# Cross-attention with a two-choice router: the router's choice of a tile moved into the next step, its rows turned on TensorE, and GpSimd given two more additions

## The chip, the core and the metric

One core of one Trainium2 chip runs the whole program. A core has TensorE (matrix products), VectorE, ScalarE and GpSimd (element work), SyncE and DMA queues for transfers. The metric is the device time of one execution in microseconds (us), the median of several runs. VectorE is DVE in the rows, ScalarE is ACT, GpSimd is POOL, TensorE is PE (PEld is its weight loads), SyncE is SP.

## What is computed

```
x = x + xattn(ctx, ctx, layernorm(x))        # one head of width 512
    scores = q k^T / sqrt(512); probs = softmax(scores); out = (probs v) Wo + bo
x = x + ffn(layernorm(x))                    # 16 experts, the best two of each token
    g = layernorm(x) @ w_router; top-2 of softmax(g), position of each token in its expert
    (capacity 512), silu(gate) * fc, proj, weighted sum of the two experts
```

`x` is 4096 x 512, the context 3202 x 512, all float32. The kernel keeps float32 accuracy by splitting every operand into two float16 halves, high and low, and multiplying three of the four pairs (`three_passes`).

## The kernel before

Three parts follow each other: `setup` (weights and context, to about 200 us), `attend` (to about 1424 us) and `experts`. The change lies in `attend` alone. It walks over 32 tiles of 128 tokens. The 3202 keys are 25 blocks of 128 and a tail of 2, and scores are held turned, keys on the partitions.

Each engine has a program of its own, a list of steps in a fixed order, and the engines meet only at semaphores. In step t, with "next" meaning tile t+1:

- **TensorE** computes the scores of the next tile in seven chunks of four key blocks (`scores(t+1, c)`, three PSUM buffers), after chunk 0 also the routing positions of tile t-2 (`places`), then the tail's scores, and then probabilities times values of tile t, block by block (`times_values(t)`). Between blocks it turns the running maximum of the next tile (`greatest`, k == 8, waits for `rm_rdy`), spreads it over the partitions (`spread`, k == 10), and computes the router's product for tile t-1 (`logits`, k == 16).
- **ScalarE** copies each chunk of scores to `s_T` (`copied`), takes exponentials in three groups, and makes the high halves of the probabilities in `pT`. Between the copies it makes the high half of the normalised rows of tile t-1 (`rows_high`, behind chunk 2) and of the query of tile t+2 (`query_high`, behind chunk 4).
- **VectorE** begins a step with the output row of tile t-1 (`residual`): it adds the two tail keys' values, scales by `rinv`, adds `xb` (x plus bias) and takes mean and variance. Then it takes running maxima over the chunks (`maximum`, L999), and between them places tile t-2 (`place`), normalises and halves the rows (`normed`, `rows_low`), turns them in 32 x 32 blocks (`row_blocks`, L1067; two DMAs through DRAM finish the turn) and normalises a query. After the last chunk it closes the maximum (`rm`, L1006), spreads it (`m_b`, L1016), subtracts it (L1019), chooses the two experts of tile t-1 (`route`) and makes the low halves of the probabilities (`low`, L1025).
- **GpSimd** in step t does `deviation(t-1)` (a power of -1/2 on one column), `add_bias(t)` (`xb`, L827), `scatter(t-2)` (two indirect DMAs), `deviation_q(t+2)` and then `sums(t+1)`, the row sums of the exponentials: seven additions of up to 512 columns and a closing one (L858 to L863).

So `residual(t)` at the head of step t+1 needs `xb` of tile t, which GpSimd made ahead of its sums in step t.

## Time and profile before

| | |
|---|---|
| median of 3 runs | 1792.59 us (1790.32 to 1793.38) |
| the profiled execution | 1790.13 us, span 1788.4 us |
| TensorE busy | 1611.5 us, 90% |
| VectorE busy | 1248.5 us, 70% |
| GpSimd busy | 744.9 us, 42% |
| ScalarE busy | 589.9 us, 33% |
| mean granted TensorE clock | 0.951 |

A row of the timeline gives start, duration, engine, line, operation, output and inputs, and in brackets how long the engine had been idle and what released it. In a group of one line the duration is the mean, in nanoseconds. Some 1.7 us lie between the span and the execution's own time.

### The profile page before, as it was taken

What the parts mean: (1) busy time and instruction counts of PE and PEld (TensorE: products, weight loads), DVE (VectorE), ACT (ScalarE), POOL (GpSimd) and SP (SyncE); (2) the same over time, 40 slices, a digit from 0 to 9 for tenths busy, and PEclk for the clock granted to TensorE, in tenths of its full rate; (3) what the DMA queues carried; (4) which work ended last, traced back from release to release, by engine and by line L of the source; (5) the groups of instructions that cost most, each with busy time, mean ns of one, the idle gap of its engine ahead of it and who ended that gap; (6) DMA issues with size and microseconds to landing.
All of it is one profiled execution on the core that took longest, in us unless ns stands there. A gap on an engine that the chain in (4) does not pass through costs nothing. (4 is left out here: it accounts for less than half of the span.)

```text
span 1788.4 us, 40760 instructions
## 1 busy us (share of the span) xinstructions
PE 1611.5 (90%) x15565; PEld 1058.9 (59%) x15565; DVE 1248.5 (70%) x2427; ACT 589.9 (33%) x902; POOL 744.9 (42%) x708
## 2 busy tenths in 40 slices
PE   8999989899998999999999899998998369999974
PEld 4444867667766667666776666776665135555430
DVE  4443277888888888888888888888888365555524
ACT  2343233233232332323323233232332025454430
POOL 0100054355443454434544345444455245665540
PEclk9999999999999999999999999999999679999985
DMA  4310112332223322233222322223221268989969
GB/s 153 90 48 7 55 29 66 62 53 47 49 69 59 59 47 47 68 62 59 47 48 70 59 58 47 47 65 64 55 45 37 43 187 186 218 202 217 199 86 375
DMA packets 339922, 155.75 MB, mean 87 GB/s; under 512 B 268642, under 2 KB 285026, under 8 KB 339876
## 3 DMA queue, kind: packets, MB, share of 16 engines
q1 hardware_dynamic: 317424, 111.05, 25.8%
q0 software_dynamic: 16896, 35.42, 10.4%
q10 hardware_dynamic: 5556, 8.66, 1.3%
q8 instruction: 29, 0.48, 0.1%
q14 instruction: 17, 0.14, 0.0%
HBM read 95.04 MB, written 60.06 MB: 87 GB/s over the span
## 5 line engine op out<-in xcount | busy, mean ns | idle before, releaser
L45 PE MATMUL sc<-qt,kT 128*128 128x128 f16 x3100 | 524.5, 219 | 3.8 <-POOL before L821 3.4
L46 PE MATMUL sc<-qt,kT 128*128 128x128 f16 x3100 | 524.4, 219 | 0.0
L47 PE MATMUL sc<-qt,kT 128*128 128x128 f16 x3100 | 524.3, 219 | 0.0
L45 PE MATMUL acc<-vv,pT 128*128 128x512 f16 x800 | 312.7, 391 | 14.3 <-DVE pT L1025 7.8
L46 PE MATMUL acc<-vv,pT 128*128 128x512 f16 x800 | 312.6, 391 | 0.0
L47 PE MATMUL acc<-vv,pT 128*128 128x512 f16 x800 | 312.0, 390 | 0.0
L45 PEld LDWEIGHTS sc<-qt,kT 128*128 128x128 f16 x3100 | 303.6, 98 | 10.4 <-POOL before L821 3.9
L46 PEld LDWEIGHTS sc<-qt,kT 128*128 128x128 f16 x3100 | 303.7, 98 | 3.5
L47 PEld LDWEIGHTS sc<-qt,kT 128*128 128x128 f16 x3100 | 303.7, 98 | 0.0
L858 POOL TENSOR_TENSOR sum<-s_T 128x512 f32<-128x512 f32 x32 | 72.7, 2273 | 378.7 <-ACT s_T L910 378.7
L858 POOL TENSOR_TENSOR sum<-sum,s_T 128x512 f32<-128x512 f32 (+1 forms) x160 | 209.5, 1309 | 31.5 <-issue 16.8
L899 ACT ACTIVATE s_T<-sc 128x512 f32<-128x512 f32 (+1 forms) x224 | 115.3, 541 | 130.4 <-PE sc L47 130.2
L999 DVE TENSOR_TENSOR rm<-rm,s_T 128x512 f32<-128x512 f32 (+1 forms) x160 | 100.5, 628 | 62.5 <-ACT s_T L899 44.7
L1477 POOL DMA_INDIRECT y_dram<-o_sb,sidx x64 | 102.5, 1601 | 99.0 <-ACT o_sb L1520 83.3
L1025 DVE TENSOR_TENSOR pT<-s_T,pT 128x1024 f16<-128x1024 f32 (+1 forms) x96 | 141.0, 1517 | 3.2 <-ACT pT L919 3.2
L910 ACT ACTIVATE s_T<-s_T,e_bias 128x1024 f32<-128x1024 f32 (+1 forms) x96 | 112.8, 1180 | 88.2 <-DVE s_T L1019 88.2
L45 PEld LDWEIGHTS acc<-vv,pT 128*128 128x128 f16 x800 | 84.5, 106 | 94.1 <-issue 14.0
L47 PEld LDWEIGHTS acc<-vv,pT 128*128 128x128 f16 x800 | 80.1, 100 | 100.8 <-issue 11.1
L46 PEld LDWEIGHTS acc<-vv,pT 128*128 128x128 f16 x800 | 79.9, 100 | 80.8 <-issue 5.3
L1019 DVE TENSOR_TENSOR s_T<-s_T,m_b 128x1024 f32<-128x1024 f32 (+1 forms) x96 | 116.1, 1265 | 2.9
L919 ACT ACTIVATE pT<-s_T 128x1024 f16<-128x1024 f32 (+1 forms) x96 | 103.4, 1077 | 1.9 <-PE acc L47 1.9
L844 POOL DMA_INDIRECT tbl_dram<-tok,idx x64 | 73.7, 1151 | 36.7 <-issue 36.7
(292 smaller groups left out, 2849.7 us busy)
## 6 DMA issues: line engine op xcount, KB each, us to landing
xq<-in_x_dram SPq DMA_DIRECT2D x32, 256.0 KB, 2.9
x_in<-in_x_dram SPq DMA_DIRECT2D x32, 256.0 KB, 2.8
raw_g<-in_L_ffn_w_gate_dram SPq DMA_DIRECT2D x16, 512.0 KB
raw_f<-in_L_ffn_w_fc_dram SPq DMA_DIRECT2D x16, 512.0 KB
raw_p<-in_L_ffn_w_proj_dram SPq DMA_DIRECT2D x16, 512.0 KB
y_dram<-x SPq DMA_DIRECT2D x32, 256.0 KB
rows_dram<-row SPq DMA_DIRECT2D x32, 256.0 KB
blocks_r<-row_bl SPq DMA_DIRECT2D x32, 256.0 KB, 2.0
```

What stands on the lines that cost most here:

```text
L45: pe.matmul(out, s_hi, m_hi, start=first, stop=False)
L46: pe.matmul(out, s_hi, m_lo, start=False, stop=False)
L47: return pe.matmul(out, s_lo, m_hi, start=False, stop=last)
L844: pool.indirect_dma_start(tbl_dram, bass.IndirectOffsetOnAxis(ap=idx[:, k:k + 1], axis=0), tok[:, k, :], None, bounds_check=2 * E * CAP - ...
L858: pool.tensor_tensor(sum4[:, 0:b - a, :], before_it, s_T[h][:, a:b, :], ALU.add)
L899: act.activation(s_T[h][:, a:b, :].rearrange("p k c -> p (k c)"), sc[c % 3][:, 0:(b - a) * P], ACT.Copy).then_inc(sc_cp, 1)
L910: act.activation(s_T[h][:, a:b, :], s_T[h][:, a:b, :], ACT.Exp, bias=e_bias[:], scale=SM / (XN_S * CTX_S)).then_inc(ex_rdy, 1)
L919: act.activation(pT[:, 0, a:b, :], s_T[h][:, a:b, :], ACT.Copy).then_inc(p_hi, 1)
L999: dve.tensor_tensor(rm[:, 0:b - a, :], so_far, s_T[h][:, a:b, :], ALU.max)
L1019: dve.tensor_tensor(s_T[h][:, a:b, :], s_T[h][:, a:b, :], m_b[:].unsqueeze(1).to_broadcast([P, b - a, P]), ALU.subtract).then_inc(sub_rdy, 1)
L1025: dve.tensor_tensor(pT[:, 1, a:b, :], s_T[h][:, a:b, :], pT[:, 0, a:b, :], ALU.subtract).then_inc(p_lo, 1)
L1477: pool.indirect_dma_start(y_dram, bass.IndirectOffsetOnAxis(ap=sidx[:, e, j:j + 1], axis=0), o_sb[:, e % 2, j, :], None, bounds_check=Y_LA ...
```

## The change

Six things move, all inside `attend`:

1. `route(t-2)` runs at the head of VectorE's step t, behind `residual`, instead of `route(t-1)` behind the subtraction. `place(t-2)` goes from chunk 1 to chunk 5, `places` on TensorE from chunk 0 to chunk 4, `router_sum` on ScalarE to chunk 3 of the next step.
2. The rows of tile t-1 are turned on TensorE (`rows_T`, eight 128 x 128 transposes into a new PSUM buffer `turn`) and copied to `xrT` by ScalarE (`rows_turned`). VectorE's block transpose and the two DMAs go.
3. The two tail keys' share of the output row leaves VectorE. VectorE divides the tail's probabilities by the row sum (`p_rel`), ScalarE scales the tail values with them (`tail_values`, two passes of 512 columns), and GpSimd adds both to `xb` (L820). `add_bias(t)` now stands behind `sums(t+1)`.
4. The rows' normalisation (`normed`) and the query's move from VectorE to ScalarE, as one more pass each in `rows_high` and `query_high`; GpSimd's `deviation_q` gets two more operations on one column.
5. `pT` is double, so `high` waits for values of tile t-2, not t-1.
6. SyncE's order changes: `load_x(t+1)` comes last in a step.

```diff
--- before.py
+++ after.py
@@ -624,3 +624,3 @@
         s_T = [buf(f"s_T{b}", [P, NK, P], F32) for b in range(2)]
-        pT = buf("pT", [P, 2, NK, P], F16)
+        pT = [buf(f"pT{b}", [P, 2, NK, P], F16) for b in range(2)]
         rm = buf("rm", [P, CH, P], F32)
...
@@ -778,9 +770,9 @@
                         store_rows(t - 1)
-                        store_row_blocks(t - 1)
                     if more_q:
                         load_xq(t + 3)
-                    if post:
-                        load_row_blocks(t - 1)
                     if turn_q:
                         turn_query(t + 2)
+                    if more_x:
+                        sp.wait_ge(xb_rdy, t + 1)
+                        load_x(t + 1)
...
@@ -826,3 +815,8 @@
                     wait_for(pool, x1_rdy, t)
-                    pool.tensor_tensor(xb[:], x_in[:], bo_row[:], ALU.add).then_inc(xb_rdy, 1)
+                    pool.tensor_tensor(xb[:], x_in[:], bo_row[:], ALU.add)
+                    for i in range(TAIL):
+                        pool.drain()
+                        pool.wait_ge(vr_rdy, TAIL * t + i + 1)
+                        added = pool.tensor_tensor(xb[:], xb[:], v_rel[:, i, :], ALU.add)
+                    added.then_inc(xb_rdy, 1)
@@ -849,3 +843,7 @@
                     pool.wait_ge(q_var, t - 1)
-                    pool.tensor_tensor(rstd_q[:], var_q[:], nhalf[:], ALU.pow).then_inc(q_rstd, 1)
+                    pool.tensor_tensor(rstd_q[:], var_q[:], nhalf[:], ALU.pow)
+                    pool.drain()
+                    pool.tensor_tensor(mr_q[:], mv_q[:, 0:1], rstd_q[:], ALU.mult)
+                    pool.drain()
+                    pool.tensor_tensor(shift_q[:], ones_f[:, 0:1], mr_q[:], ALU.subtract).then_inc(q_rstd, 1)
@@ -867,11 +865,10 @@
                         deviation(t - 1)
-                        add_bias(t)
-                    if post and placed:
-                        scatter(t - 2)
                     if more_q:
                         deviation_q(t + 2)
+                    if post and placed:
+                        scatter(t - 2)
                     if more:
                         sums(t + 1, 1 - h)
+                    add_bias(t)
 
-                add_bias(0)
                 sums(0, 0)
...
@@ -916,11 +913,25 @@
                     act.wait_ge(ex_rdy, NG * t + g + 1)
-                    if not isinstance(t, int) or t > 0:
-                        act.wait_ge(pv_part, NG * (t - 1) + g + 1)
-                    act.activation(pT[:, 0, a:b, :], s_T[h][:, a:b, :], ACT.Copy).then_inc(p_hi, 1)
+                    if not isinstance(t, int) or t > 1:
+                        act.wait_ge(pv_part, NG * (t - 2) + g + 1)
+                    act.activation(pT[h][:, 0, a:b, :], s_T[h][:, a:b, :], ACT.Copy).then_inc(p_hi, 1)
 
                 def rows_high(t):
+                    act.wait_ge(mv_rdy, t + 1)
+                    wait_for(act, r_pe, t)
+                    act.activation(xs2[:], x1[:], ACT.Identity, bias=neg_mean[:]).then_inc(xs_rdy, 1)
                     act.wait_ge(xs_rdy, t + 1)
+                    act.wait_ge(rs_rdy, t + 1)
                     wait_for(act, r_out, 16 * t)
-                    wait_for(act, rb_rdy, t)
-                    act.activation(row16[:, 0:D], xs2[:], ACT.Copy, scale=XN_S).then_inc(xs_hi, 1)
+                    act.activation(row16[:, 0:D], xs2[:], ACT.Copy, scale=rstd[:]).then_inc(xs_hi, 1)
+
+                def tail_values(t):
+                    act.wait_ge(rinv_rdy, t + 1)
+                    wait_for(act, xb_rdy, t)
+                    for i in range(TAIL):
+                        act.activation(v_rel[:, i, :], v_tail[:, i, :], ACT.Copy, scale=p_rel[:, i:i + 1]).then_inc(vr_rdy, 1)
+
+                def rows_turned(t):
+                    act.wait_ge(r_pe, t + 1)
+                    wait_for(act, lg_pe, t)
+                    act.activation(xrT[:], turn[:], ACT.Copy).then_inc(r_in, 1)
@@ -933,9 +944,13 @@
                 def query_high(t):
-                    act.wait_ge(q_xs, t - 1)
+                    act.wait_ge(q_rstd, t - 1)
                     wait_for(act, qb_rdy, t - 2)
+                    act.activation(xqs[:], xq[:], ACT.Identity, bias=shift_q[:], scale=rstd_q[:]).then_inc(q_xs, 1)
+                    act.wait_ge(q_xs, t - 1)
                     act.activation(q16[:, 0:D], xqs[:], ACT.Copy, scale=XN_S).then_inc(q_hi, 1)
 
-                def step(t, h, post, more, more_q, copies=True):
+                def step(t, h, post, more, more_q, copies=True, placed=True):
                     for c in range(NCH if more and copies else 0):
                         copied(t + 1, 1 - h, c)
+                        if c == 3 and post and placed:
+                            router_sum(t - 2)
                         if c == 2 and post:
@@ -945,4 +960,7 @@
                     if post and not more:
+                        router_sum(t - 2)
                         rows_high(t - 1)
+                        tail_values(t)
                     if more:
+                        tail_values(t)
                         tail_exp(t + 1)
@@ -951,2 +969,4 @@
                         high(t + 1, 1 - h, 0)
+                    if post:
+                        rows_turned(t - 1)
                     if more:
@@ -954,3 +974,3 @@
                         high(t + 1, 1 - h, 1)
-                    if post:
+                    if post and not more:
                         router_sum(t - 1)
...
@@ -1024,3 +1045,3 @@
                     dve.wait_ge(p_hi, NG * t + g + 1)
-                    dve.tensor_tensor(pT[:, 1, a:b, :], s_T[h][:, a:b, :], pT[:, 0, a:b, :], ALU.subtract).then_inc(p_lo, 1)
+                    dve.tensor_tensor(pT[h][:, 1, a:b, :], s_T[h][:, a:b, :], pT[h][:, 0, a:b, :], ALU.subtract).then_inc(p_lo, 1)
@@ -1029,3 +1050,2 @@
                     dve.tensor_tensor(rs_v[:], p_tail[:, 0:1], p_tail[:, 1:2], ALU.add)
-                    dve.tensor_copy(p_held[:], p_tail[:])
                     dve.drain()
@@ -1036,3 +1056,6 @@
                     dve.drain()
-                    dve.reciprocal(rinv[:], rs_v[:]).then_inc(rinv_rdy, 1)
+                    dve.reciprocal(rinv[:], rs_v[:])
+                    dve.drain()
+                    wait_for(dve, vr_rdy, TAIL * t)
+                    dve.tensor_scalar(p_rel[:], p_tail[:], rinv[:], None, ALU.mult).then_inc(rinv_rdy, 1)
@@ -1043,7 +1066,4 @@
                     wait_for(dve, x1_out, 16 * t)
-                    for i in range(TAIL):
-                        dve.scalar_tensor_tensor(out=x1[:], in0=v_tail[:, i, :], scalar=p_held[:, i:i + 1],
-                                                 in1=x1[:] if i else acc[:], op0=ALU.mult, op1=ALU.add)
-                        dve.drain()
-                    dve.scalar_tensor_tensor(out=x1[:], in0=x1[:], scalar=rinv[:], in1=xb[:],
+                    wait_for(dve, xs_rdy, t)
+                    dve.scalar_tensor_tensor(out=x1[:], in0=acc[:], scalar=rinv[:], in1=xb[:],
                                              op0=ALU.mult, op1=ALU.add).then_inc(x1_rdy, 1)
@@ -1054,7 +1074,4 @@
                     dve.drain()
-                    dve.tensor_scalar(var_e[:], mv[:, 1:2], EPS, None, ALU.add).then_inc(mv_rdy, 1)
-
-                def normed(t):
-                    dve.wait_ge(rs_rdy, t + 1)
-                    dve.tensor_scalar(xs2[:], x1[:], mv[:, 0:1], rstd[:], ALU.subtract, ALU.mult).then_inc(xs_rdy, 1)
+                    dve.tensor_scalar(neg_mean[:], mv[:, 0:1], -1.0, None, ALU.mult)
+                    dve.tensor_scalar(var_e[:], mv[:, 1:2], EPS, XN_S ** -2, ALU.add, ALU.mult).then_inc(mv_rdy, 1)
@@ -1062,8 +1079,5 @@
                     dve.wait_ge(xs_hi, t + 1)
-                    dve.scalar_tensor_tensor(out=row16[:, D:2 * D], in0=xs2[:], scalar=XN_S, in1=row16[:, 0:D],
+                    dve.scalar_tensor_tensor(out=row16[:, D:2 * D], in0=xs2[:], scalar=rstd[:], in1=row16[:, 0:D],
                                              op0=ALU.mult, op1=ALU.subtract).then_inc(xs_lo, 1)
 
-                def row_blocks(t):
-                    dve.transpose(row_bl[:], row16[:]).then_inc(rb_rdy, 1)
-
                 def query_blocks(t):
@@ -1126,2 +1140,3 @@
                     if c == 3:
+                        wait_for(dve, q_xs, t - 2)
                         dve.wait_ge(q_ld, 16 * (t - 1))
@@ -1132,7 +1147,2 @@
                         dve.tensor_scalar(var_q[:], mv_q[:, 1:2], EPS, None, ALU.add).then_inc(q_var, 1)
-                    if c == 4:
-                        dve.wait_ge(q_rstd, t - 1)
-                        dve.tensor_scalar(shift_q[:], mv_q[:, 0:1], rstd_q[:], 1.0, ALU.mult, ALU.subtract)
-                        dve.drain()
-                        dve.tensor_scalar(xqs[:], xq[:], rstd_q[:], shift_q[:], ALU.mult, ALU.subtract).then_inc(q_xs, 1)
                     if c == 5:
@@ -1147,9 +1157,8 @@
                         maximum(t + 1, 1 - h, c)
-                        if c == 1 and post and placed:
+                        if c == 0 and post and placed:
+                            route(t - 2)
+                        if c == 5 and post and placed:
                             place(t - 2)
                         if c == 2 and post:
-                            normed(t - 1)
-                            rows_low(t - 1)
-                        if c == 3 and post:
-                            row_blocks(t - 1)
+                                rows_low(t - 1)
                         if more_q:
@@ -1157,7 +1166,5 @@
                     if not more:
+                        route(t - 2)
                         place(t - 2)
-                        normed(t - 1)
                         rows_low(t - 1)
-                        dve.drain()
-                        row_blocks(t - 1)
                     inverse(t)
@@ -1165,3 +1172,3 @@
                         shift(t + 1, 1 - h, more_q)
-                    if post:
+                    if not more:
                         route(t - 1)
...
@@ -1246,3 +1250,10 @@
 
-                def times_values(t, post, more):
+                def rows_T(t):
+                    pe.wait_ge(xs_lo, t + 1)
+                    wait_for(pe, r_in, t)
+                    for k in range(2 * KT):
+                        last = pe.transpose(turn[:, k, :], row16[:, k * P:(k + 1) * P], ident16[:])
+                    last.then_inc(r_pe, 1)
+
+                def times_values(t, h, post, more):
                     wait_for(pe, x1_rdy, t)
...
@@ -1263,2 +1274,4 @@
                             spread(t + 1)
+                        if post and k == (2 if more else 8):
+                            rows_T(t - 1)
                         if post and k == 16:
...
@@ -1287,6 +1300,6 @@
 
-                def step(t, post, more, placed=True):
+                def step(t, h, post, more, placed=True):
                     for c in range(NCH if more else 0):
                         scores(t + 1, c)
-                        if c == 0 and placed:
+                        if c == 4 and placed:
                             places(t - 2)
...
```

How the order moves, as the two built programs show it. In the first pair, GpSimd's loop: end of `sums` and what follows until the next step's scatter. Before:

```order
L858 TENSOR_TENSOR sum<-sum,s_T 128x512 [waits ex_rdy] x2
L858 TENSOR_TENSOR sum<-sum,s_T 128x128 [waits ex_rdy]
L860 TENSOR_TENSOR sum<-sum 128x256
L863 TENSOR_TENSOR sum<-sum 128x128 [waits rs_pe]
L831 TENSOR_TENSOR rstdb<-var_eb,nhalf 128x1 [waits mv_rdy]
L825 ISA
L827 TENSOR_TENSOR xb<-x_in,bo_row 128x512 [waits x1_rdy,x_ld]
```

Now:

```order
L856 TENSOR_TENSOR sum<-sum,s_T 128x512 [waits ex_rdy] x2
L856 TENSOR_TENSOR sum<-sum,s_T 128x128 [waits ex_rdy]
L858 TENSOR_TENSOR sum<-sum 128x256
L861 TENSOR_TENSOR sum<-sum 128x128 [waits rs_pe]
L814 REGISTER_ALU
L816 TENSOR_TENSOR xb<-x_in,bo_row 128x512 [waits x1_rdy,x_ld]
L819 ISA
L820 TENSOR_TENSOR xb<-xb,v_rel 128x512 [waits vr_rdy]
L819 REGISTER_ALU
L820 TENSOR_TENSOR xb<-xb,v_rel 128x512 [waits vr_rdy]
L825 TENSOR_TENSOR rstdb<-var_eb,nhalf 128x1 [waits mv_rdy]
```

Three additions of 512 columns now stand between the last sum and `deviation`, where `deviation` and one addition stood.

In the second pair, VectorE's loop at the head of a step. Before:

```order
L592 ISA [waits xb_rdy,pv_part]
L1045 SCALAR_TENSOR_TENSOR x<-v_tail,p_held,acc 128x512 [waits x1_out]
L1045 SCALAR_TENSOR_TENSOR x<-v_tail,p_held,x 128x512
L1048 SCALAR_TENSOR_TENSOR x<-x,rinv,xb 128x512
L1051 BN_STATS st6b<-x 128x6
L1053 BN_AGGR mvb<-st6b 128x2
L1055 TENSOR_SCALAR var_eb<-mvb 128x1
L997 ISA
L999 TENSOR_TENSOR rm<-s_T 128x512 [waits sc_cp]
```

Now (the choice goes on for eight more rows before the first maximum):

```order
L592 ISA [waits xb_rdy,pv_part]
L1068 SCALAR_TENSOR_TENSOR x<-acc,rinv,xb 128x512 [waits xs_rdy,x1_out]
L1071 BN_STATS st6b<-x 128x6
L1073 BN_AGGR mvb<-st6b 128x2
L1075 TENSOR_SCALAR neg_mean<-mvb 128x1
L1076 TENSOR_SCALAR var_eb<-mvb 128x1
L592 REGISTER_ALU
L1100 TENSOR_SCALAR lg<-ps_m 128x16 [waits lg_pe,rx_done]
L1102 SCALAR_TENSOR_TENSOR lg<-ps_m,lg 128x16
L1088 TENSOR_REDUCE m<-lg 128x1
L1090 SCALAR_TENSOR_TENSOR hit<-lg,m,rev 128x16
L1093 TENSOR_REDUCE r<-hit 128x1
```

Two passes of 512 columns went, thirteen small operations came.

In the third, ScalarE in step 1 of the new program, from the exponentials of tile 1 to the end of tile 2's copies:

```order
L907 ACTIVATE s_T<-s_T,e_bias 128x1152 [waits sub_rdy]
L916 ACTIVATE pT<-s_T 128x1024 [waits ex_rdy]
L916 ACTIVATE pT<-s_T 128x1152 [waits ex_rdy]
L896 ACTIVATE s_T<-sc 128x512 [waits sum_rdy,p_lo,sc_pe] x3
L921 ACTIVATE xs<-x,neg_mean 128x512 [waits mv_rdy]
L925 ACTIVATE row<-xs,rstdb 128x512 [waits rs_rdy,xs_rdy]
L896 ACTIVATE s_T<-sc 128x512 [waits sum_rdy,p_lo,sc_pe] x2
L947 ACTIVATE xqs<-xq,shift_q,rstd_q 128x512 [waits qb_rdy,q_rstd]
L949 ACTIVATE q<-xqs 128x512 [waits q_xs]
L896 ACTIVATE s_T<-sc 128x512 [waits sum_rdy,p_lo,sc_pe]
```

L921 and L947 are new; each stands ahead of a copy that VectorE's next maximum needs.

## Rows read from the trace of the kernel before

**Rows 1.** Waits of TensorE, 244 to 1375 us: total us, times, longest.

```profile
PE ps_x L1234 <- DVE rm L1006: 66.3, 28, 2.6
```

**Rows 2.** One line, 290 to 1350 us: durations, first and last start.

```profile
L1048 DVE SCALAR_TENSOR_TENSOR x<-x,rinv,xb x29: 750/751/753, 297.9 to 1347.1; 128x512 f32<-128x512 f32 x29
```

**Rows 3.** Timeline of TensorE about the turned maximum: start, us, engine, line.

```profile
728.51 0.33 PE L1234 MATMUL ps_x<-ident,rm 128*128 128x128 f32 x1 [2.47 <-DVE rm L1006]
729.54 0.63 PE L45 MATMUL acc<-vv,pT 128*128 128x512 f16 x1
...
766.42 0.38 PE L45 MATMUL acc<-vv,pT 128*128 128x512 f16 x1
767.07 0.38 PE L45 MATMUL acc<-vv,pT 128*128 128x512 f16 x1
```

**Rows 4.** Timeline of VectorE, one step and the next one's head and end.

```profile
709.31 0.74 DVE L1045 SCALAR_TENSOR_TENSOR x<-v_tail,p_held,acc 128x512 f32<-128x512 f32 x1
...
714.19 0.79 DVE L1106 TENSOR_TENSOR P<-e_two,P 128x1 f32 x1 [0.28 <-issue]
...
717.05 0.53 DVE L1059 TENSOR_SCALAR xs<-x,mvb,rstdb 128x512 f32<-128x512 f32 x1
718.42 0.69 DVE L1063 SCALAR_TENSOR_TENSOR row<-xs,row 128x512 f16<-128x512 f32 x1 [0.83 <-ACT row L925]
...
719.88 1.24 DVE L1067 STREAM_TRANSPOSE row_bl<-row 128x1024 f16<-128x1024 f16 x1
...
722.03 0.15 DVE L1132 TENSOR_SCALAR var_q<-mv_q 128x1 f32<-128x1 f32 x1
...
724.98 0.69 DVE L999 TENSOR_TENSOR rm<-rm,s_T 128x512 f32<-128x512 f32 x1 [1.18 <-ACT s_T L899]
...
728.16 0.29 DVE L1006 TENSOR_TENSOR rm<-rm 128x128 f32<-128x128 f32 x1
...
731.49 0.29 DVE L1016 COPY m_b<-ps_y 128x128 f32<-128x128 f32 x1 [0.68 <-PE ps_y L1240]
...
746.97 0.73 DVE L1045 SCALAR_TENSOR_TENSOR x<-v_tail,p_held,acc 128x512 f32<-128x512 f32 x1
...
765.91 0.29 DVE L1006 TENSOR_TENSOR rm<-rm 128x128 f32<-128x128 f32 x1
...
768.48 0.25 DVE L1016 COPY m_b<-ps_y 128x128 f32<-128x128 f32 x1
```

**Rows 5.** Timeline of VectorE at the last tile, where GpSimd is idle.

```profile
1408.40 0.69 DVE L1063 SCALAR_TENSOR_TENSOR row<-xs,row 128x512 f16<-128x512 f32 x1 [0.69 <-ACT row L925]
...
1418.02 0.17 DVE L1086 TENSOR_SCALAR lg<-ps_m 128x16 f32<-128x16 f32 x1 [7.59 <-PE ps_m L1277]
...
1420.90 0.16 DVE L1098 COPY R<-r 128x2 f32<-128x2 f32 x1
```

**Rows 6.** Timeline of GpSimd in the same step: first and last sum.

```profile
734.36 2.28 POOL L858 TENSOR_TENSOR sum<-s_T 128x512 f32<-128x512 f32 x1 [11.52 <-ACT s_T L910]
...
745.97 1.40 POOL L863 TENSOR_TENSOR sum<-sum 128x128 f32<-128x128 f32 x1
```

**Rows 7.** GpSimd's first and last sum of tile 1, a step without a choice.

```profile
250.28 2.27 POOL L858 TENSOR_TENSOR sum<-s_T 128x512 f32<-128x512 f32 x1 [14.68 <-ACT s_T L910]
...
262.90 0.46 POOL L863 TENSOR_TENSOR sum<-sum 128x128 f32<-128x128 f32 x1
```

**Rows 8.** VectorE at the end of that step: the first output row.

```profile
259.55 0.73 DVE L1045 SCALAR_TENSOR_TENSOR x<-v_tail,p_held,acc 128x512 f32<-128x512 f32 x1
```

**Rows 9.** Timeline of GpSimd near the end: an addition beside small VectorE operations.

```profile
1383.60 1.25 POOL L827 TENSOR_TENSOR xb<-x_in,bo_row 128x512 f32<-128x512 f32 x1
```

**Rows 10.** Timeline of TensorE: first product of a chunk, and what follows the chunk.

```profile
702.63 0.22 PE L45 MATMUL sc<-qt,kT 128*128 128x128 f16 x1
...
705.31 0.18 PE L1284 MATMUL ps_m<-oh,before 128*128 128x32 bf16 x1
```

**Rows 11.** Timeline of ScalarE: the first group's high halves.

```profile
735.32 1.04 ACT L919 ACTIVATE pT<-s_T 128x1024 f16<-128x1024 f32 x1
```

More of the change, by code:

```diff
@@ L634, in attend @@
         p_tail = buf("p_tail", [P, TAIL], F32)
-        p_held = buf("p_held", [P, TAIL], F32)
+        p_rel = buf("p_rel", [P, TAIL], F32)
+        v_rel = buf("v_rel", [P, TAIL, D], F32)
+        neg_mean = buf("neg_mean", [P, 1], F32)
+        mr_q = buf("mr_q", [P, 1], F32)
         sum4 = buf("sum4", [P, CH, P], F32)
@@ L1311, in _ @@
                 pe.wait_ge(wr_lo, 1)
-                times_values(0, False, True)
-                step(1, True, True, False)
-                with pe.Fori(2, NT - 2) as t:
-                    step(t, True, True)
-                step(NT - 2, True, True)
-                step(NT - 1, True, False)
+                times_values(0, 0, False, True)
+                step(1, 1, True, True, False)
+                with pe.Fori(1, NT // 2 - 1) as m:
+                    for h in range(2):
+                        step(2 * m + h, h, True, True)
+                step(NT - 2, 0, True, True)
+                step(NT - 1, 1, True, False)
+                rows_T(NT - 1)
                 logits(NT - 1)
```

49 lines of the change are left out of this document (19 added, 30 removed).

## The prediction

> **What bounds the kernel now.** I read first who waited for whom on TensorE, because it is the busiest engine. Between 244 and 1375 us it has one wait of weight: 28 times, 66.3 us in all, it stands at the turned maximum until VectorE has closed it [rows 1]. That is 2.4 us a step. A step takes (1347.1 - 297.9) / 28 = 37.5 us [rows 2], so TensorE's own work is about 35.1 us and VectorE sets the pace. The timeline of VectorE shows its loop, and I cut it at two instructions: R, the start of the output row (L1045), and M, the start of `m_b` (L1016). R is at 709.31, the maximum is closed at 728.16 + 0.29 = 728.45, M is at 731.49, the next R at 746.97; a step later the same points are 746.97, 766.20 and 768.48 [rows 4]. R to closed maximum is thus 19.1 to 19.2 us. Closed maximum to M is 3.0 us in one step and 2.3 in the next. Where it is 3.0, TensorE had idled 2.47 us and its next products took 0.63 instead of 0.38 us, which is the lower of its two clock levels (1.2 instead of 2.4 GHz) [rows 3].
>
> M to R is 15.5 us today, all of it VectorE's own work (subtraction, choice, low halves). GpSimd's sums run beside it: they start at 734.36, 2.9 us behind M, and end at 745.97 + 1.40 = 747.37 [rows 6]. They end 0.4 us behind the next R, and nobody waits for them, because `xb` of that tile was made a step earlier. This is the point to watch: `add_bias` is moved behind the sums, and R waits for it.
>
> **The change part by part, R to closed maximum.** Old value 19.14 us [rows 4].
> - Two passes over the tail's values go: 2 x (0.74 + 0.08 of drain) = -1.6. `neg_mean` comes: +0.1.
> - The choice comes to the head of the step. With GpSimd idle it takes 1418.02 to 1421.06, 3.0 us for its thirteen operations [rows 5]. At the head GpSimd has one column to do, so I take +3.0.
> - `normed` and the wait for ScalarE behind it: 718.42 - 717.05 = -1.4. ScalarE now makes both passes in the time of the choice. The block transpose: -1.2. `place` meets no large addition at chunk 5: L1106 took 0.79 where a one-column operation takes 0.16 [rows 4, 5]: -0.6.
> - The query. From `var_q` to the maximum of chunk 5 took 724.98 - 722.03 = 2.95 us, and 1.18 of it was a wait for ScalarE's copy [rows 4]. ScalarE makes the query in front of that copy. Two VectorE operations leave this chain (about 0.9), two GpSimd operations on one column (0.35 each, an estimate: the 0.17 of a gap and as much of work) and a ScalarE pass (0.7, an estimate from 1.04 for twice the width [rows 11]) come in: +0.5. VectorE saves nothing here; it waits for what it no longer computes.
> - `p_rel` for `p_held`: +0.2.
>
> Sum: 19.1 - 1.6 + 0.1 + 3.0 - 1.4 - 1.2 - 0.6 + 0.5 + 0.2 = 18.1 us.
>
> **Closed maximum to M.** 2.3 us at the full clock, 3.0 at the lower [rows 4]. I take 2.3.
>
> **M to the next R.** On VectorE it falls to subtraction and low halves, some 11 us. On GpSimd the first sum still starts 2.9 us behind M. The sums took 747.37 - 734.36 = 13.0 us with the choice beside them. Tile 1 had no choice beside its sums, just as every tile now, and there they took 262.90 + 0.46 - 250.28 = 13.1 us [rows 6, 7]. So taking the choice away gives GpSimd nothing: what held it up are VectorE's large subtractions, and they stay. I take 13.0. Then `add_bias`: three additions of 512 columns, one behind the other, at 1.25 us each [rows 9] and about 0.17 between dependent ones, together 4.3 us with the wake-up of VectorE. VectorE is idle by then, so nothing blocks them; were it not, 1.4 each. M to R is 2.9 + 13.0 + 4.3 = 20.2 us instead of 15.5. `tail_values` on ScalarE is done before M and hidden; queued behind the new wait at R is all of VectorE's step, and for VectorE wait ScalarE's halves and TensorE.
>
> Here the Trainium skill speaks against the change: GPSIMD Engine Reference, section 8, "Key points", has VectorE about twice as fast at element work. The rows have 0.74 against 1.25, a factor of 1.7. By the page's factor `add_bias` would take 5.0 and the result be some 19 us later than mine. A second page, SBUF — State Buffer, section "Who interferes with whom", says that of VectorE and GpSimd the one that starts second is blocked wholly. By it GpSimd might win back some of its sums when the choice's six two-input operations of 0.17 us leave: up to 1.0 us a step, or 29 us in all. Rows 6 and 7 show no such gain.
>
> **A step** then takes 18.1 + 2.3 + 2.9 + 13.0 + 4.3 = 40.6 us instead of 37.5, +3.1. Over 29 periods that is +90.
>
> **TensorE as a check.** A block of values takes 0.65 us and a chunk of scores 705.31 - 702.63 = 2.68 [rows 3, 10]. The eight transposes add 8 x 0.056 = 0.45. `logits` (k == 16) is reached 3.6 us behind M. It needs the turned rows, which ScalarE copies only behind two exponentials and a high half: that ends 735.32 + 1.04 = M + 4.9 [rows 11], the copy another 1.0 later. So TensorE waits 2.3 us there. Eight blocks and five chunks on, at M + 24.8, it reaches `places`, which needs the choice: R + 5.1, that is M + 25.3. From there chunks 5 and 6 (2.7 + 0.7), the tail's scores and the row sum (0.7, an estimate), nine blocks (5.8) and the transposes (0.45) take 10.3 us, to R + 15.4. The maximum closes at R + 18.1, so TensorE waits 2.7 us more and is not the bound. SyncE's new order costs nothing: x of a tile has a whole step to land.
>
> **The ends.** The first output row stood at 259.55 [rows 8]. Now it waits for tile 1's sums, which end at 263.36 [rows 7], and for 4.3 us of additions: +8.1. At the last tile the way from low half to logits, 1418.02 - 1409.09 = 8.9 us through two DMAs [rows 5], becomes transposes, one copy and products, about 2.3: -6.6. The two passes saved there are lost again, since `deviation` stands behind a scatter. Together +1.5.
>
> Sum: +91.5. The profiled execution's own 1790.1 becomes 1881.6; it lies 2.5 us below the median of 1792.6, and on that the forecast is **1884 us**, slower by 5%.
>
> **Rivals.**
> 1. *The lower clock each step.* TensorE waits twice a step for 2.3 to 2.7 us, and 2.47 sufficed in rows 3. If M comes 3.0 us behind the maximum each time, the period is 41.3 and the time 1793 + 29 x 3.8 + 1.5 = 1905. For it: the waits are longer than before. Against it: the windows of the lower clock may fall where TensorE has slack (2.7 us).
> 2. *GpSimd is not the bound, TensorE is.* If sums and additions cost less (9.3 us for the sums is the least: five at 1.25, the three smaller ones 1.6, gaps 1.4), R comes at M + 16.5. Then TensorE's 35.1 + 0.45 and its wait of 2.3 at `logits` make 37.9, and the time is 1793 + 12 + 1.5 = 1806. Against it: rows 6 and 7 agree on 13.
> 3. *Faster.* The same short sums, and the turned rows in time too (copied before M + 3.6): the period is 18.1 + 2.3 + 16.5 = 36.9, the time 1793 - 17 + 1.5 = 1777. It turns at M to R = 17.1 us; I forecast 20.2. VectorE does lose 4 us of work between R and M and 4 behind M, which speaks for it if the wait for `xb` is not the last one.
> 4. *The moves do nothing*, because the old wait just changes its name: within 4 us of 1793.
>
> **Chances.** Forecast 0.65, rival 1 0.22, rival 2 0.08, rival 3 0.03, rival 4 0.02. About 0.2% is what a measurement of this kernel can tell from no change: faster 0.03, same 0.02, slower 0.95. For the range: the sums blocked 1.0 us less give 1855, the lower clock in each step 1905. I take 1856 to 1910; it leaves out rivals 2 to 4 and little else.
>
> **What would show it.** Periods of L1068 of 40 to 41.5 us. VectorE idle some 8 us ahead of L1068, released by GpSimd's L820. L820 starting straight behind L861 and L816. The choice in about 3.0 us. A wait of about 2.3 us ahead of the maximum of chunk 5, released by ScalarE. TensorE waiting at the router's product for ScalarE's copy of `turn`. I am wrong if `xb` is ready before VectorE asks, or if the sums run in 10 us.

## The result, and the profile after

| | before | changed |
|---|---|---|
| median of 4 runs | 1791.45 us (1789.8 to 1793.38) | 1890.49 us (1889.22 to 1898.3) |
| span of the profiled execution | 1788.4 us | 1888.2 us |
| ratio | | 1.0562, 95% interval 1.053 to 1.0593 |

The changed kernel is 99 us slower. First the page of its profile: the busy time of each engine, and the group of the output row.

```profile
PE 1652.8 (88%) x15821; PEld 1074.0 (57%) x15821; DVE 1038.8 (55%) x2271; ACT 718.9 (38%) x1060; POOL 807.5 (43%) x832
...
L1068 DVE SCALAR_TENSOR_TENSOR x<-acc,rinv,xb 128x512 f32<-128x512 f32 x32 | 24.0, 751 | 237.9 <-POOL xb L820 223.1
```

VectorE lost 210 us of work (1248.5 before), and the kernel is longer. The 210 us came back as idle time: 237.9 us ahead of one line, 223.1 of it for GpSimd's last addition. The waits of the changed kernel from 260 to 1470 us (total, times, longest) say the same:

```profile
DVE x L1068 <- POOL xb L820: 223.1, 29, 8.8
...
DVE rm L1020 <- ACT s_T L896: 72.4, 36, 2.5
PE ps_m L1287 <- ACT xrT L936: 62.8, 30, 2.3
PE ps_x L1238 <- DVE rm L1027: 60.9, 29, 3.0
```

TensorE now has two waits a step where it had one [rows 1]: the old one at the turned maximum (`ps_x`), and a new one for the turned rows (`xrT`). The starts of the output row (R) in the changed kernel, 300 to 1400 us, give the step:

```profile
L1068 DVE SCALAR_TENSOR_TENSOR x<-acc,rinv,xb x27: 750/751/752, 299.8 to 1364.6; 128x512 f32<-128x512 f32 x27
```

(1364.6 - 299.8) / 26 = 40.95 us, where it was 37.5 [rows 2]. Now one step of VectorE, cut as in [rows 4] at R (L1068) and M (L1037):

```profile
873.49 0.75 DVE L1068 SCALAR_TENSOR_TENSOR x<-acc,rinv,xb 128x512 f32<-128x512 f32 x1 [7.68 <-POOL xb L820]
...
875.58 0.17 DVE L1100 TENSOR_SCALAR lg<-ps_m 128x16 f32<-128x16 f32 x1
...
878.45 0.16 DVE L1112 COPY R<-r 128x2 f32 x1
...
882.86 0.15 DVE L1147 TENSOR_SCALAR var_q<-mv_q 128x1 f32<-128x1 f32 x1
...
886.33 0.69 DVE L1020 TENSOR_TENSOR rm<-rm,s_T 128x512 f32<-128x512 f32 x1 [2.46 <-ACT s_T L896]
...
891.62 0.29 DVE L1027 TENSOR_TENSOR rm<-rm 128x128 f32<-128x128 f32 x1
...
894.20 0.25 DVE L1037 COPY m_b<-ps_y 128x128 f32<-128x128 f32 x1
894.54 3.63 DVE L1040 TENSOR_TENSOR s_T<-s_T,m_b 128x1024 f32<-128x1024 f32 x3
...
914.01 0.75 DVE L1068 SCALAR_TENSOR_TENSOR x<-acc,rinv,xb 128x512 f32<-128x512 f32 x1 [7.66 <-POOL xb L820]
...
931.97 0.29 DVE L1027 TENSOR_TENSOR rm<-rm 128x128 f32<-128x128 f32 x1
...
935.77 0.29 DVE L1037 COPY m_b<-ps_y 128x128 f32<-128x128 f32 x1 [1.05 <-PE ps_y L1244]
```

And GpSimd between the M of 894.20 and the R of 914.01, the answer to [rows 6]:

```profile
897.04 2.26 POOL L856 TENSOR_TENSOR sum<-s_T 128x512 f32<-128x512 f32 x1 [3.88 <-ACT s_T L907]
...
909.10 0.46 POOL L861 TENSOR_TENSOR sum<-sum 128x128 f32<-128x128 f32 x1
909.52 1.27 POOL L816 TENSOR_TENSOR xb<-x_in,bo_row 128x512 f32<-128x512 f32 x1
910.99 1.27 POOL L820 TENSOR_TENSOR xb<-xb,v_rel 128x512 f32<-128x512 f32 x1 [0.21 <-issue]
912.47 1.27 POOL L820 TENSOR_TENSOR xb<-xb,v_rel 128x512 f32<-128x512 f32 x1 [0.21 <-issue]
```

The loop reads: R, 18.4 us to the closed maximum (891.62 + 0.29 = 891.91), 2.3 to M, 2.8 to the first sum, 12.5 of sums (to 909.10 + 0.46 = 909.56), 4.45 of additions, R again. Nothing else lies in between: 18.4 + 2.3 + 2.8 + 12.5 + 4.45 = 40.5.

The same cut through every step of the two timelines gives these means (the last four rows are of kernels that the experiments describe below):

| mean of the steps, us | R to closed maximum | closed maximum to M | M to next R | period |
|---|---|---|---|---|
| before (28 steps) | 19.2 | 2.8 | 15.4 | 37.5 |
| changed (26) | 18.3 | 2.8 | 19.8 | 40.95 |
| one part alone, on the kernel before (28) | 18.65 | 2.7 | 17.25 | 38.6 |
| query late (28) | 16.0 | 2.5 | 19.8 | 38.3 |
| choice back (28) | 15.4 | 2.5 | 20.4 | 38.3 |
| two sums fewer (28) | 18.5 | 2.6 | 17.0 | 38.1 |

The whole loss of a period lies between M and R, where GpSimd's sums and additions are: +4.4 us, of which 0.9 comes back on the way from R to the closed maximum.

The ends of the `attend` part. Tile 1's first and last sum on GpSimd, and the first output row on VectorE:

```profile
247.93 2.28 POOL L856 TENSOR_TENSOR sum<-s_T 128x512 f32<-128x512 f32 x1 [12.10 <-ACT s_T L907]
...
260.02 0.46 POOL L861 TENSOR_TENSOR sum<-sum 128x128 f32<-128x128 f32 x1
```

```profile
264.64 0.75 DVE L1068 SCALAR_TENSOR_TENSOR x<-acc,rinv,xb 128x512 f32<-128x512 f32 x1 [8.78 <-POOL xb L820]
...
1508.42 0.75 DVE L1068 SCALAR_TENSOR_TENSOR x<-acc,rinv,xb 128x512 f32<-128x512 f32 x1
...
1522.35 0.16 DVE L1136 TENSOR_TENSOR ia<-ia,ib 128x2 f32<-128x2 f32 x1
```

The first row comes 264.6 - 259.55 = 5.0 us later than before [rows 8]. From the first to the last output row it is 1243.8 us, against 1143.2 before (259.55 to 1402.79): +100.6. From the last output row to the last position of the router (`ia`, to 1522.51) it is 14.1 us, against 20.5 before (1402.79 to 1423.27): -6.4. Together +99.2, of the 99.8 by which the span grew.

### The profile page after: what moved, and what is told of

Read it like the earlier page. It is cut to its first block and busy times, and to the rows that moved or that the text cites. A ratio compares the mean times of both kernels' runs of the same rounds, so it can differ in the third digit from the quotient of the medians.

```text
span 1888.2 us, 41578 instructions
## 1 busy us (share of the span) xinstructions
PE 1652.8 (88%) x15821; PEld 1074.0 (57%) x15821; DVE 1038.8 (55%) x2271; ACT 718.9 (38%) x1060; POOL 807.5 (43%) x832
## 5 line engine op out<-in xcount | busy, mean ns | idle before, releaser
L45 PE MATMUL acc<-vv,pT 128*128 128x512 f16 x800 | 321.2, 401 | 4.3 <-DVE pT L1046 4.3
L46 PE MATMUL acc<-vv,pT 128*128 128x512 f16 x800 | 320.4, 400 | 0.0
L47 PE MATMUL acc<-vv,pT 128*128 128x512 f16 x800 | 319.8, 400 | 0.0
L856 POOL TENSOR_TENSOR sum<-sum,s_T 128x512 f32<-128x512 f32 (+1 forms) x160 | 248.6, 1554 | 31.9 <-issue 17.4
L896 ACT ACTIVATE s_T<-sc 128x512 f32<-128x512 f32 (+1 forms) x224 | 119.1, 546 | 359.3 <-PE sc L47 339.3
L1046 DVE TENSOR_TENSOR pT<-s_T,pT 128x1024 f16<-128x1024 f32 (+1 forms) x96 | 178.0, 1879 | 79.0 <-ACT pT L916 79.0
L1020 DVE TENSOR_TENSOR rm<-rm,s_T 128x512 f32<-128x512 f32 (+1 forms) x160 | 99.9, 625 | 100.1 <-ACT s_T L896 80.3
L1068 DVE SCALAR_TENSOR_TENSOR x<-acc,rinv,xb 128x512 f32<-128x512 f32 x32 | 24.0, 751 | 237.9 <-POOL xb L820 223.1
L47 PEld LDWEIGHTS acc<-vv,pT 128*128 128x128 f16 x800 | 81.9, 102 | 106.0 <-issue 20.7
L45 PEld LDWEIGHTS acc<-vv,pT 128*128 128x128 f16 x800 | 86.2, 108 | 85.2 <-issue 19.6
L46 PEld LDWEIGHTS acc<-vv,pT 128*128 128x128 f16 x800 | 81.6, 102 | 82.1 <-issue 14.6
L1040 DVE TENSOR_TENSOR s_T<-s_T,m_b 128x1024 f32<-128x1024 f32 (+1 forms) x96 | 116.2, 1265 | 2.9
## 6 DMA issues: line engine op xcount, KB each, us to landing
y_sb<-y_dram SPq DMA_DIRECT2D x16, 512.0 KB, 15.4
```

What stands on the lines that cost most here:

```text
L45: pe.matmul(out, s_hi, m_hi, start=first, stop=False)
L46: pe.matmul(out, s_hi, m_lo, start=False, stop=False)
L47: return pe.matmul(out, s_lo, m_hi, start=False, stop=last)
L856: pool.tensor_tensor(sum4[:, 0:b - a, :], before_it, s_T[h][:, a:b, :], ALU.add)
L896: act.activation(s_T[h][:, a:b, :].rearrange("p k c -> p (k c)"), sc[c % 3][:, 0:(b - a) * P], ACT.Copy).then_inc(sc_cp, 1)
L1020: dve.tensor_tensor(rm[:, 0:b - a, :], so_far, s_T[h][:, a:b, :], ALU.max)
```

## The experiments

Three explanations stand against each other. In G, the loop through GpSimd sets the step. In Q, the query's and the choice's new places alone cost the time. In T, TensorE's two waits and its lower clock do. The expectations, as recorded before each run, are quoted; in them e1 to e10 number the runs in the order in which they stand here. S is a second loop beside G's, B the case that TensorE's own work bounds the step, P that small operations beside the sums are what costs. Each kernel is the changed one with the edit shown, unless it says otherwise. Ratios are to the kernel before on the same chip; periods are taken between output rows in the stretch from 290 to 1390 us.

### The additions ahead of the sums

```diff
                     if post and placed:
                         scatter(t - 2)
+                    add_bias(t)
                     if more:
                         sums(t + 1, 1 - h)
-                    add_bias(t)
```

> The changed kernel, with add_bias(t) put ahead of sums(t+1) on GpSimd instead of behind them. Theory G (the loop that sets the period is VectorE from the output row to m_b, then GpSimd's sums and three additions, then the output row): the 7.7 us that VectorE idles ahead of L1068 go, the output row follows the low halves at once, and the period falls from 40.9 us to TensorE's bound, its own 35.6 us plus its wait for the turned rows, which grows from 2.1 to some 3 or 4 us, so 38 to 39.5 us. The first output row comes 8 us earlier too. Time 1800 to 1850 us, 1830 the likeliest. Rival Q (ScalarE's query pass and the choice on VectorE are what costs): the period stays near 40.9 and only the 8 us at the start are won, 1882 us. Rival T (TensorE's waits and its lower clock): the same 1882.

Measured: 1872.22 us (1869.19 to 1875.71), ratio 1.0447 (1.0427 to 1.0468), period (1387.6 - 291.4) / 27 = 40.6. The wait for `xb` is gone and the step is hardly shorter. This was a miss: 1800 to 1850 us were expected. The waits of this kernel from 300 to 1380 us:

```profile
DVE rm L1020 <- ACT s_T L896: 173.3, 134, 2.1
...
PE ps_m L1287 <- ACT xrT L936: 95.0, 26, 3.7
...
DVE x L1068 <- PE acc L47: 36.1, 21, 2.6
```

VectorE now waits for chunks of scores (L1020) and for values (L1068), both TensorE's; TensorE waits for the turned rows, 3.7 us in each step instead of 2.1. Timelines of VectorE, GpSimd, ScalarE and TensorE in this kernel, behind an M at 884.89:

```profile
884.89 0.25 DVE L1037 COPY m_b<-ps_y 128x128 f32<-128x128 f32 x1
885.23 5.79 DVE L1040 TENSOR_TENSOR s_T<-s_T,m_b 128x1024 f32<-128x1024 f32 x3
```

```profile
885.46 2.12 POOL L820 TENSOR_TENSOR xb<-xb,v_rel 128x512 f32<-128x512 f32 x1 [0.21 <-issue]
```

```profile
890.70 1.00 ACT L936 ACTIVATE xrT<-turn 128x1024 f16<-128x1024 f16 x1
```

```profile
891.76 0.27 PE L1287 MATMUL ps_m<-w_r,xrT 128*128 128x32 f16 x4 [3.66 <-ACT xrT L936]
...
892.36 0.63 PE L46 MATMUL acc<-vv,pT 128*128 128x512 f16 x1
```

The last addition and the first sum run beside VectorE's subtraction (L1040), which takes 5.79 us where it took 3.63. ScalarE's exponentials come later for it, and behind them the copy of the turned rows: it ends at M + 6.8 where it ended at M + 5.7 (898.94 + 1.00). TensorE waits 3.66 us, and its next products run at the lower of its two clock levels (0.63 instead of 0.38 us).

This is a second loop, and it is TensorE's: its own 35.5 us (35.1 and the transposes), 3.65 of this wait, 0.35 at the diagonal (`ps_y`, for VectorE's `diag`). The values' products averaged 0.404 us here from 300 to 1380 us, and 0.380 where TensorE did not wait (`both edits`, below); each at the lower clock takes 0.25 us more, so that it is about 7 of 75 products a step (an estimate), and they follow each other 0.2 us later (0.43 instead of 0.22), 1.4 us in all. Together 40.9, against 40.6 measured. The expectation had the wait (3 to 4 us) and TensorE's own work; the 1.4 us of lower clock and the 0.35 were missing from it.

This loop was not 40.6 us long in the changed kernel. There TensorE waited 2.1 us for the turned rows and another 2.1 at the maximum (54.8 and 55.4 us in 26 steps, 300 to 1380 us), so it had time to spare. The edit shortened GpSimd's loop and, by putting the additions beside the subtraction, lengthened TensorE's. How long TensorE's loop is without that, the experiments on the query, the choice and the sums show below: about 38 us.

### The turned rows earlier

```diff
                         rows_high(t - 1)
                         tail_values(t)
+                    if post and more:
+                        rows_turned(t - 1)
                     if more:
                         tail_values(t)
...
-                    if post:
+                    if post and not more:
                         rows_turned(t - 1)
```

> The changed kernel, with ScalarE's copy of the turned rows put ahead of the tail values instead of behind two exponentials and a high half. Theory G: TensorE's 2.1 us wait at the router's product goes, but TensorE was not the bound, so the period stays at 40.9 us less at most 0.4 us of lower clock: 1878 to 1892 us. Rival T (TensorE's waits set the pace): 2.1 us off each step, about 1830 us.

Measured: 1886.46 us (1885.55 to 1888.76), ratio 1.0528 (1.051 to 1.0545), period 40.97. As G expected: TensorE's wait for the turned rows vanishes and nothing follows. Waits of this kernel, 300 to 1380 us, of VectorE and of TensorE:

```profile
DVE x L1070 <- POOL xb L820: 236.0, 26, 9.1
```

```profile
PE ps_x L1240 <- DVE rm L1029: 78.2, 26, 3.3
PE ps_m L1299 <- DVE oh L1097: 43.8, 27, 2.5
```

TensorE arrives earlier and waits elsewhere instead: 122 us here in 26 steps, 110 in the changed kernel. The period stays at 40.97, with M to the next R at 19.8 us as before: whatever TensorE gains it spends waiting for GpSimd's loop.

### Both edits

The two diffs above together.

> The changed kernel with both edits: add_bias ahead of the sums and the copy of the turned rows early. Theory G with TensorE as the next bound: neither wait is left, TensorE runs through, period 35.3 to 36.2 us, time 1725 to 1760 us, faster than the kernel before. If the two edits only added up (no shared bound) it would be e1's gain plus e2's. If another bound lies close behind (GpSimd's sums running into the next step), 37 us and 1780 us.

Measured: 1746.14 us (1741.55 to 1747.87), ratio 0.9739 (0.9718 to 0.976). Starts of the output row in this kernel, 290 to 1390 us, and the wait in which TensorE lost most, 300 to 1380 us:

```profile
L1070 DVE SCALAR_TENSOR_TENSOR x<-acc,rinv,xb x31: 736/737/750, 293.1 to 1365.4; 128x512 f32<-128x512 f32 x31
```

```profile
PE ps_y L1246 <- DVE diag L1033: 13.7, 28, 0.6
```

The period is 1072.3 / 30 = 35.7 us, TensorE's own work, and TensorE hardly waits (13.7 us in 28 steps is its largest wait). Alone the edits were worth 18 and 4 us, together 144. The first edit takes GpSimd's loop of 40.95 us away and leaves TensorE's, which it stretches to 40.6; the second takes the wait out of TensorE's loop, which by itself is not the longest. Only with both is neither left. Here the additions still run beside the subtraction; the period shows no cost of it, since the copy of the turned rows no longer stands behind it.

### One part alone, on the kernel before

Only the order of `add_bias` and of `load_x` is taken over into the kernel before: no additions, no choice, nothing else. The move of `load_x` on SyncE is left out of the diff here.

```diff
-                        add_bias(t)
                     if post and placed:
                         scatter(t - 2)
                     if more_q:
                         deviation_q(t + 2)
                     if more:
                         sums(t + 1, 1 - h)
+                    add_bias(t)
 
-                add_bias(0)
                 sums(0, 0)
```

> The kernel before, with one part of the change alone: add_bias(t) behind sums(t+1) on GpSimd, still one addition, and load_x last in SyncE's step, as in the changed kernel. Nothing moves on VectorE, ScalarE or TensorE. Theory G: the output row comes at m_b + 2.9 + 13.0 + 1.4 = 17.3 us instead of 15.5, period about 38.8 us instead of 37.5, first row some 5 us later: 1825 to 1845 us. Rivals Q and T: no part of what they name is touched, 1790 to 1795 us.

Measured: 1822.14 us (1818.8 to 1826.56), ratio 1.016 (1.0143 to 1.0177), period (1380.0 - 300.1) / 28 = 38.6. Waits of this kernel, 300 to 1380 us:

```profile
DVE x L1044 <- POOL xb L827: 47.3, 27, 1.8
```

So one addition behind the sums already makes a wait of 1.7 us in each step: M to R grows from 15.4 to 17.25 us, and 1.1 us reaches the period. That is some 30 of the 99 us, with one addition where the changed kernel has three. The time lies 3 us under the range expected: the period fits (38.8 expected), but the first row came 3.5 us later (263.01 against 259.55) and not 5. `load_x` is not what does it: the addition starts straight behind the last sum (in one step the sum begins at 913.19 and takes 1.39, the addition starts at 914.54).

### The query behind the last chunk

```diff
-                        if c == 4 and more_q:
+                        if c == 6 and more_q:
                             query_high(t + 2)
...
-                    if c == 5:
+                    if c == 6:
                         dve.wait_ge(q_hi, t - 1)
```

> The changed kernel, with ScalarE's two query passes behind its last copy instead of ahead of the copy of chunk 5, and VectorE's low half of the query behind chunk 6. Theory G (the loop is 20.7 us on VectorE from output row to m_b and 19.8 us from m_b through GpSimd to the output row): VectorE's 2.5 us wait ahead of the maximum of chunk 5 goes, the period falls by about 2.3 us to 38.6, 1815 to 1835 us. Theory S (a second loop, through ScalarE's copy of the turned rows and TensorE, is as long as GpSimd's and would hold the period by itself, as e1's 40.6 us suggest): both loops pass through this wait, so 1820 to 1840 too. Rival T (TensorE's lower clock sets the pace): under 10 us of gain, 1880 us.

Measured: 1815.7 us (1814.49 to 1817.74), ratio 1.0149 (1.0131 to 1.0167), period 1072.5 / 28 = 38.3. The wait for `xb` stays whole, 7.65 us each time (300 to 1380 us):

```profile
DVE x L1068 <- POOL xb L820: 214.3, 28, 7.7
```

The wait of 2.46 us ahead of the maximum of chunk 5 thus lies on the loop: without it R to the closed maximum is 2.35 us shorter, closed maximum to M 0.25, and the period 2.65.

### The choice back behind the subtraction

```diff
                         maximum(t + 1, 1 - h, c)
-                        if c == 0 and post and placed:
-                            route(t - 2)
...
                     if not more:
-                        route(t - 2)
                         place(t - 2)
...
                         shift(t + 1, 1 - h, more_q)
-                    if not more:
+                    if post:
                         route(t - 1)
```

> The changed kernel, with route(t-1) put back behind the subtraction, beside GpSimd's sums, everything else as changed. Theory G: the choice's 3.0 us leave the way from output row to m_b, and between m_b and the output row VectorE idles 7.7 us, so the 6 us that the choice takes there are free: period 37.9, 1795 to 1815 us, within 1% of the kernel before. Rival P (the small operations beside the sums hold GpSimd up or are held up by it, which the change is meant to avoid): no gain, or a loss, 1890 us and more.

Measured: 1813.87 us (1811.01 to 1816.13), ratio 1.0142 (1.0122 to 1.0162), period (1374.0 - 301.4) / 28 = 38.3. Waits, 300 to 1380 us:

```profile
DVE x L1068 <- POOL xb L820: 80.8, 28, 2.9
```

The choice goes into the idle stretch ahead of L1068, which shrinks from 7.7 to 2.9 us. It is not free there. GpSimd in this kernel, behind an M at 893.60:

```profile
906.26 1.41 POOL L861 TENSOR_TENSOR sum<-sum 128x128 f32<-128x128 f32 x1
907.63 2.25 POOL L816 TENSOR_TENSOR xb<-x_in,bo_row 128x512 f32<-128x512 f32 x1
910.09 2.13 POOL L820 TENSOR_TENSOR xb<-xb,v_rel 128x512 f32<-128x512 f32 x1 [0.21 <-issue]
```

The choice pushes VectorE's low halves (906.14 to 911.09) behind the sums and onto the additions. The sums shrink from 12.5 to 11.2 us, two of the three additions take 2.25 and 2.13 instead of 1.27, and M to the next R is 20.4 us instead of 19.8. So the choice costs about 0.55 us here; at the head of the step it cost 2.9 us of the way to the closed maximum. With 0.25 us less from there to M, that makes the 2.65 us by which the period is shorter.

### Two sums fewer

The additions of chunks 3 and 5 are left out of the row sums, so this kernel divides by sums that lack them.

```diff
-                    for c in range(1, NCH):
+                    for c in (1, 2, 4, 6):
```

> The changed kernel, with two of GpSimd's seven additions of a tile's sums left out (chunks 3 and 5 are not summed, so the row sums are too small). It takes 2 x 1.5 us from GpSimd alone. Theory G: the period falls by up to 3.0 us, to 37.9 or to the next bound: 1800 to 1830 us. Rivals Q and T: GpSimd is not on the path, 1885 to 1892 us. If the second loop through the turned rows is nearly as long, little is won: 1870 us.

Measured: 1802.95 us (1801.09 to 1804.61), ratio 1.0081 (1.0062 to 1.0099), period (1358.2 - 292.2) / 28 = 38.1. Waits, 300 to 1380 us:

```profile
DVE x L1068 <- POOL xb L820: 152.4, 27, 5.7
```

GpSimd's sums lie on the loop with their whole length: two additions fewer shorten the sums from 12.5 to 9.75 us, M to the next R by 2.8 and the period by 2.9.

In this experiment and the two ahead of it the period is 38.1 to 38.3 us, and in all three TensorE has almost nothing left to spare. Of the kernel with two sums fewer, 300 to 1380 us:

```profile
PE ps_m L1287 <- ACT xrT L936: 64.3, 28, 2.3
...
PE ps_x L1238 <- DVE rm L1027: 4.3, 9, 0.5
```

The wait for the turned rows is 2.3 us a step, and the wait at the maximum, 2.1 us a step in the changed kernel, is down to 0.15 (0.25 and 0.3 with the query late and with the choice back). A step less its waits is 35.6 to 35.8 us. So with the additions behind the sums TensorE's loop is about 35.7 + 2.3 = 38.0 us long: 3 us shorter than GpSimd's in the changed kernel, and next in line.

### On top of both edits

Three kernels carry the two edits of `both edits`: one with the choice back as well, one with the query late as well, one with all four.

> The fast version (additions ahead of the sums, turned rows copied early), with route(t-1) put back behind the subtraction. TensorE bounds that version (35.7 us a step, its own work), so by theory B the choice's place costs nothing either way, 1738 to 1750 us. If the choice beside the sums costs what it did before (VectorE 6.4 instead of 3.0 us) and VectorE is near its bound, slower: 1760 us. If TensorE's wait for the choice ahead of places is felt, faster by 0.3 us a step: 1735 us.

Measured: 1742.14 us (1738.52 to 1744.22), ratio 0.9733 (0.9715 to 0.9751), period 35.6.

> The fast version (additions ahead of the sums, turned rows copied early, as e3) and the query passes late as in e5. In e3 VectorE still waits for ScalarE's copies about 3 us a step. Theory B (TensorE's own work of 35.7 us bounds e3): no change, 1738 to 1750 us. If VectorE's loop is still the bound, up to 2 us a step: 1690 us.

Measured: 1739.53 us (1737.69 to 1742.23), ratio 0.9717 (0.9699 to 0.9736), period 35.6.

> All four edits on the changed kernel: additions ahead of the sums, turned rows early, query late, choice back behind the subtraction. Theory B: 1735 to 1748 us, not to be told from e3, e8 and e9. If the choice beside the sums closes VectorE's slack, which e8 did not show: 1760 us.

Measured: 1738.42 us (1732.73 to 1742.37), ratio 0.9701 (0.9679 to 0.9724), period 35.45.

With `both edits` (0.9739) these are four kernels whose intervals overlap one another. Late query and old choice were worth some 75 us each in the changed kernel; here both together are worth 8 us at most, or nothing: VectorE and GpSimd have slack, and TensorE's own 35.5 us remain. The early choice makes no measurable difference in this form (0.9739 with it, 0.9733 with the choice in its old place). All four are faster than both the kernel before and the changed one; the fastest, at 1738.42 us, is 3.0% faster than the kernel before.

## Why the forecast held, point by point

The forecast was 1884 us, range 1856 to 1910; measured 1890.49.

- **The loop through GpSimd.** Right. R waits for `xb` 29 times, 7.7 us each. Taking a term out of the loop shortens the period by about that term (the query's wait 2.65, the choice 2.65 of its 3.0, two additions 2.9), and putting only the order of `add_bias` into the kernel before lengthens it by 1.1.
- **R to closed maximum.** Forecast 18.1, measured 18.4 and 18.25 in the two steps shown, 18.3 on average. The choice took 875.58 to 878.61, 3.03 us (forecast 3.0). From `var_q` to the maximum of chunk 5 it was 3.47 (forecast 2.95 + 0.5), with a wait of 2.46 (forecast 2.3).
- **Closed maximum to M.** Forecast 2.3. It was 2.3 in one step and 935.77 - 932.26 = 3.5 in the next, where VectorE waited 1.05 us for a spread that TensorE made at its lower clock. The mean is 2.8 us, and in 11 of 26 steps it is above 2.8. This is the undersized term, and what rival 1 describes happens in some of the steps. But it is no cost of the change: in the kernel before the mean was 2.8 as well (13 of 28 steps above 2.8). The forecast took the faster of the two steps that it had read. The mean granted clock from 300 to 1380 us was 0.96, and 0.98 before.
- **Sums and additions.** 12.5 and 4.45 us against 13.0 and 4.3: M to R 19.8 against 20.2. The prediction named VectorE's large subtractions as what holds the sums up. They reach only the first sum (894.54 to 898.17, the sum starts at 897.04); the rest is held up by the low halves, as the last section shows. The Trainium skill's factor of about two (GPSIMD Engine Reference, section 8) would have had 5.0 for the additions; the rows have 1.27 a piece against VectorE's 0.75, a factor of 1.7 as in the kernel before.
- **The step.** 40.95 against 40.6 forecast: 0.35 us by 29 is 10 us, more than the whole miss of 6.5; the ends took some back. That the total came this close is in part luck: the terms of the step were off by +0.2, +0.5 and -0.4 us, and the ends by -3 us in all.
- **The ends.** The start was forecast at +8.1 and was +5.0: tile 1's sums began 2.3 us earlier than before [rows 7] and took 12.55 us instead of 13.1. The end was forecast at -6.6 and was -6.4.
- **TensorE as a check.** Right in the changed kernel, and for its reason. It waited 2.1 us for the turned rows (forecast 2.3) and 2.1 on average at the maximum (forecast 2.7), and was not the bound; the wait at `places` of half a microsecond that the forecast also had does not show. A step less its waits was longer than forecast, 36.7 us where the kernels with one term taken out have 35.7; the granted clock was 0.96 here and 0.98 to 0.99 there.
- **Rival 2** (short sums, then TensorE's loop of 37.9 us, 1806 us) was priced right: the kernel with two sums fewer has sums of 9.75 us, a period of 38.1 and 1802.95 us, with TensorE's wait of 2.3 for the turned rows. Its condition was out of reach for these sums, though: the 9.3 us count the first sum, which takes 2.26, as 1.25. What the forecast did not see is that the wait of 2.3 depends on what GpSimd does beside the subtraction. With the additions there it became 3.66 us with lower-clocked products behind it, and TensorE's loop went from 38.0 to 40.6.
- **Rival 3** (a faster kernel if the turned rows are in time and the sums are short) was not met, and its condition was not tried. The faster kernels have the turned rows in time and the additions ahead of the sums, with the sums as long as ever (13.3 us).
- Not tried: giving part of GpSimd's sums to another engine, and less work on TensorE, which bounds the kernels with both edits. Nor was it tried which of the other parts of the change (the double `pT`, the passes moved to ScalarE, the rows turned on TensorE) make the kernels with both edits faster than the kernel before.

## What to carry to other kernels

Before a step is moved behind another on the same engine, write out the loop from its consumer back to itself and add it up: here one operation set behind the sums closed a loop that had been open, and the 210 us of work taken off VectorE turned to idle time. If the loop is to be broken by an edit, add up the next longest loop as well, with the durations that it will have when operations fall beside other ones than before. Here the next loop was 38.0 us long and the edit itself made it 40.6, so that single edits (18 and 4 us) said little about both together (144 us).

## What the runs showed of the hardware that was not expected

In the change the choice no longer runs beside GpSimd's sums, and yet the sums stayed nearly as long (12.5 against 13.0 us). The groups of the kernel before by shape, 300 to 1380 us: GpSimd's 512-column additions, VectorE's low halves, and the last two small additions.

```profile
L858 POOL TENSOR_TENSOR sum<-sum,s_T 128x512 f32<-128x512 f32 x116 | 147.1, 1268 | 25.2 <-issue 16.8
...
L1025 DVE TENSOR_TENSOR pT<-s_T,pT 128x1024 f16<-128x1024 f32 x58 | 75.7, 1343 | 0.0
...
L860 POOL TENSOR_TENSOR sum<-sum 128x256 f32<-128x256 f32 x29 | 44.1, 1521 | 4.1
...
L863 POOL TENSOR_TENSOR sum<-sum 128x128 f32<-128x128 f32 x29 | 40.4, 1392 | 4.1
```

The same of the changed kernel:

```profile
L856 POOL TENSOR_TENSOR sum<-sum,s_T 128x512 f32<-128x512 f32 x104 | 190.0, 1827 | 22.8 <-issue 15.4
L1046 DVE TENSOR_TENSOR pT<-s_T,pT 128x1024 f16<-128x1024 f32 x52 | 84.7, 1630 | 67.1 <-ACT pT L916 67.1
...
L858 POOL TENSOR_TENSOR sum<-sum 128x256 f32<-128x256 f32 x26 | 18.9, 726 | 3.7
L861 POOL TENSOR_TENSOR sum<-sum 128x128 f32<-128x128 f32 x26 | 11.9, 457 | 3.7
```

Before, the small choice ran beside the large additions, and the low halves beside the small ones, which took 1.52 and 1.39 instead of 0.73 and 0.46 us. With the choice gone the low halves slide forward onto the large additions: these take 1.83 instead of 1.27, the low halves 1.63 instead of 1.34, and the small additions run free. The time lost to each other moved rather than went. The kernel with the choice back shows the same from the other side: there the 512-column additions of the sums are at 1.27 again, the low halves at 1.34, and it is the additions to `xb` that are long (2.25 and 2.13). That fits the Trainium skill, SBUF — State Buffer, section "Who interferes with whom", where a VectorE operation with two inputs contends with GpSimd's reads and the order of issue decides who is blocked; which of the two is blocked in each case was not tested apart. The first experiment shows the size in another place: VectorE's three subtractions, which have two inputs as well, took 5.79 us beside additions and 3.63 with none.
